# Keeping the normalized input as two fp16 parts, and forming queries and keys by three fp16 products each

**Profiler page.** One profiled execution on the slowest core, in us unless ns is written; L12 is line 12 of the kernel. 1 busy time (PEld: TensorE's weight loads), 2 busy tenths in 40 slices (PEclk: granted clock), 3 DMA queues, 4 the chain that ended last, 5 costly groups with the idle time before them and its releaser, 6 DMA issues. The chain is left out here.

```text
span 456.8 us, 14807 instructions
## 1 busy us (share of the span) xinstructions
PE 417.2 (91%) x4677; PEld 326.6 (71%) x4740; DVE 334.9 (73%) x853; ACT 331.5 (73%) x686; POOL 245.0 (54%) x299
## 2 busy tenths in 40 slices
PE   3888899999978899999999999999999999998874
PEld 2677788888854577777777777777777777776653
DVE  4064998888666678877878678886887768887773
ACT  2223466666642889889988898988998899987791
POOL 4023466666500456765667656775566656675512
PEclk9996999999997999999999999999999999999989
DMA  4704444444232232343333432324223242343011
GB/s 139 205 24 156 141 158 171 162 162 177 100 81 71 59 93 58 82 110 83 89 85 76 113 92 69 92 70 117 86 69 97 71 121 76 73 111 80 26 48 47
DMA packets 49399, 45.00 MB, mean 99 GB/s; under 512 B 5923, under 2 KB 38484, under 8 KB 49364
## 3 DMA queue, kind: packets, MB, share of 16 engines
q1 hardware_dynamic: 49364, 44.55, 34.0%
HBM read 11.80 MB, written 4.19 MB: 35 GB/s over the span
## 5 line engine op out<-in xcount | busy, mean ns | idle before, releaser
L458 POOL TENSOR_TENSOR big<-big 128x512 f16<-128x512 f32 x120 | 160.4, 1349 | 120.3 <-ACT big L539 117.3
L533 ACT ACTIVATE big<-bank,s_unit 128x512 f32<-128x512 f32 x192 | 131.4, 687 | 36.5 <-PE bank L1066 24.1
L782 DVE TENSOR_REDUCE neg_max<-bank 128x2 f32<-128x512 f32 (+1 forms) x192 | 130.0, 680 | 12.4 <-PE bank L1040 9.8
L539 ACT CAST big<-big 128x512 f16<-128x512 f32 x192 | 114.0, 613 | 0.0
L1038 PE MATMUL bank<-k_stack,q_stack 96*128 96x128 f16 (+1 forms) x512 | 74.9, 249 | 8.7 <-DVE neg_max L782 5.4
L1090 PEld LDWEIGHTS bank<-v_w,big 128*128 128x128 f16 x768 | 60.8, 96 | 10.9 <-issue 1.9
L1090 PE MATMUL bank<-v_w,big 128*128 128x33 f16 x768 | 65.3, 178 | 2.6 <-DVE big L775 2.6
L1092 PE MATMUL bank<-v_w,big 128*128 128x33 f16 x768 | 65.1, 177 | 0.0
L1091 PE MATMUL bank<-v_w,big 128*128 128x32 f16 x768 | 65.1, 177 | 0.0
L1091 PEld LDWEIGHTS bank<-v_w,big 128*128 128x128 f16 x768 | 59.5, 96 | 0.9
L775 DVE TENSOR_TENSOR big<-big 128x512 f16<-128x512 f32 x72 | 59.7, 838 | 0.3 <-ACT big L539 0.3
(11 more groups left out here) (152 smaller groups left out, 786.3 us busy)
## 6 DMA issues: line engine op xcount, KB each, us to landing
big<-big SPq DMA_DIRECT2D x32, 321.0 KB, 2.5
q_stack<-q_hi SPq DMA_DIRECT2D x64, 128.0 KB, 2.6
x_in<-L_attn_x SPq DMA_DIRECT2D x32, 128.0 KB, 2.2
q_stack<-q_lo SPq DMA_DIRECT2D x64, 64.0 KB, 2.2
x_in<-L_attn_x SPq DMA_DIRECT2D x16, 256.0 KB, 3.0
out<-zth SPq DMA_DIRECT2D x16, 256.0 KB, 3.1
v_w<-v_all SPq DMA_DIRECT2D x16, 132.0 KB, 2.1
k_stack<-k_parts SPq DMA_DIRECT2D x30, 64.0 KB, 2.1
```

Source lines behind the costliest of these rows:

```text
L458: nc.gpsimd.tensor_tensor(p_lo[:, b % 2, t, :], probs[:, t, :], p_hi[:, b % 2, t, :], ALU.subtract).then_inc(lo_rest, 1)
L533: nc.scalar.activation(probs[:, t, :], bank[4 + t % 2][:, :], ACT.Exp, scale=s_unit[:, 0, t // 3:t // 3 + 1]).then_inc(exp_ok, 1)
L539: nc.scalar.copy(p_hi[:, b % 2, t, :], probs[:, t, :]).then_inc(p_hi_ok, 1)
L782: nc.vector.tensor_reduce(neg_max[:, b % 2, blk, R * g + heads.start:R * g + heads.stop], bank[2 + u % 2][:, :].rearrange("p (h k) -> p h ...
```

**Starting point.**

| | before |
|---|---|
| time, median of 3 runs (lowest to highest) | 456.65 us (455.79 to 458.24) |
| profiled execution: time, span | 458.94 us, 456.8 us |
| granted TensorE clock, mean | 0.976 |
| busy: PE, PEld, DVE, ACT, POOL | 417.2, 326.6, 334.9, 331.5, 245.0 us |

**Task.**

```python
xn = _layernorm(x, axis=-1)                       # x: 32 x 256 x 128, f32
# s = attention(xn):
q = (x @ wq).reshape(Bq, Tq, N_KV, N_REP, HEAD_DIM)
k_lat = (x @ wk_down).reshape(Bq, Tq, N_KV, D_LAT)
v_lat = (x @ wv_down).reshape(Bq, Tq, N_KV, D_LAT)
k = jnp.einsum('bkhl,ld->bkhd', k_lat, wk_up)
scores = jnp.einsum('bqhrd,bkhd->bhrqk', q, k) * scale     # then the causal mask
probs = jax.nn.softmax(scores, axis=-1)                    # then @ v, @ wo
# g = silu(ffn(xn)), the expert chosen from the last token:
h = jax.nn.gelu(jnp.einsum('bsh,bhf->bsf', hidden_states, w1) + b1[sel][:, None, :], approximate=False)
reasoned = jnp.einsum('bsf,bfh->bsh', h, w2) + b2[sel][:, None, :]
out = reasoned @ Wo + bo
g = silu(hidden_states + 0.3 * out)
x = x + s * g
```

**Modification.** The kept copy of `xT`, one f32 array, becomes two fp16 arrays in the same bytes: ScalarE writes the rounded value, POOL subtracts it from `xT` and writes the remainder. The weights `A` and `wkd` are split likewise once, on DVE. Each f32 product for queries and keys becomes three fp16 products summed in PSUM: high by high, high weights by low input, low weights by high input. A new semaphore, `xT_rest`, says that the remainder is made; DVE waits for it before it overwrites `xT` two sequences later, and TensorE before it forms queries.

```diff
-        xnT_all = sb("xnT_all", [128, B, T])
+        x_store = sb("x_store", [128, B * T])
+        xnT_parts = x_store[:, :].bitcast(f16).rearrange("p (b i t) -> p b i t", b=B, i=2)
+        A_parts = sb("A_parts", [128, 2, H * L], f16)
+        wkd_parts = sb("wkd_parts", [128, 2, G * L], f16)
...
# POOL, step1, between the power of sequence s and the add of sequence s-4
+                b = s - 3
+                if live(b, looped):
+                    made = count(pool, b + o + 1, looped)
+                    pool.wait_ge(pool_const, 2)
+                    pool.wait_ge(xT_kept, made)
+                    own = xnT_parts[:, bass.ds(b + o, 1), :, :].rearrange("p o i t -> p (o i) t")
+                    nc.gpsimd.tensor_tensor(own[:, 1, :], xT[:, b % 2, :], own[:, 0, :], ALU.subtract).then_inc(xT_rest, 1)
...
# ScalarE, step1
-                    nc.scalar.copy(xnT_all[:, bass.ds(b + o, 1), :].rearrange("p o t -> p (o t)"), xT[:, b % 2, :]).then_inc(xT_kept, 1)
+                    nc.scalar.copy(xnT_parts[:, bass.ds(b + o, 1), 0, :].rearrange("p o t -> p (o t)"), xT[:, b % 2, :]).then_inc(xT_kept, 1)
...
# DVE, step1, ahead of the copy into xT
                         dve.wait_ge(xT_kept, b + o - 1)
+                        dve.wait_ge(xT_rest, b + o - 1)
...
# DVE, key_units (step 5); the same two operations follow for A in scaled_queries (step 9)
+                dve.wait_ge(kq_dve, 5)
+                nc.vector.tensor_copy(wkd_parts[:, 0, :], wkd[:, :]).then_inc(parts_step, 1)
+                dve.wait_ge(parts_step, 1)
+                nc.vector.tensor_tensor(wkd_parts[:, 1, :], wkd[:, :], wkd_parts[:, 0, :], ALU.subtract).then_inc(parts_step, 1)
...
# TensorE, step2
+                def products(at, weights, columns, b):
+                    mm(at, weights[:, 0, columns], xnT(b, 0), start=True, stop=False)
+                    mm(at, weights[:, 0, columns], xnT(b, 1), start=False, stop=False)
+                    return mm(at, weights[:, 1, columns], xnT(b, 0), start=False, stop=True)
...
-                    mm(k_bank(b, looped)[0:G * L, 0:T], wkd[:, :], xnT(b), start=True, stop=True).then_inc(k_ps, 1)
+                    products(k_bank(b, looped)[0:G * L, 0:T], wkd_parts, slice(0, G * L), b).then_inc(k_ps, 1)
...
                     for g in range(G):
-                        last = mm(bank[0][:, T * g:T * g + T], A[:, 128 * g:128 * g + 128], xnT(b), start=True, stop=True)
+                        last = products(bank[0][:, T * g:T * g + T], A_parts, slice(128 * g, 128 * g + 128), b)
```

More of the change, by code:

```diff
@@ L101, in layernorm_mla_attention_times_routed_ffn_gate @@
         b2o_row = flat[0:E, 4224:4224 + D]
-        flat2 = xnT_all[:, :, :].rearrange("p b t -> p (b t)")
+        flat2 = x_store[:, :]
         W2_sb = flat2[:, 0:2048].rearrange("p (e f h) -> p e f h", e=E, f=FB)
@@ L181, in layernorm_mla_attention_times_routed_ffn_gate @@
         eps_add, rstd_ok, xn_ok = sem("eps_add"), sem("rstd_ok"), sem("xn_ok")
-        xT_ps, xT_ok, xT_kept, xb_ok = sem("xT_ps"), sem("xT_ok"), sem("xT_kept"), sem("xb_ok")
+        xT_ps, xT_ok, xT_kept, xT_rest, xb_ok = sem("xT_ps"), sem("xT_ok"), sem("xT_kept"), sem("xT_rest"), sem("xb_ok")
         wsel_ld = [sem(f"wsel_ld{c}") for c in range(CYC)]
@@ L193, in layernorm_mla_attention_times_routed_ffn_gate @@
         s_ps, max_ok, mT_ps, m_row_ok = (sem(n) for n in ("s_ps", "max_ok", "mT_ps", "m_row_ok"))
-        kq_dve, kq_pe = sem("kq_dve"), sem("kq_pe")
+        kq_dve, kq_pe, parts_step = sem("kq_dve"), sem("kq_pe"), sem("parts_step")
         st_ps, exp_ok = sem("st_ps"), sem("exp_ok")
@@ L756, in scaled_queries @@
                 last.then_inc(kq_dve, 1)
+                dve.wait_ge(kq_dve, 13)
+                nc.vector.tensor_copy(A_parts[:, 0, :], A[:, :]).then_inc(parts_step, 1)
+                dve.wait_ge(parts_step, 3)
+                nc.vector.tensor_tensor(A_parts[:, 1, :], A[:, :], A_parts[:, 0, :], ALU.subtract).then_inc(parts_step, 1)
             for s in range(3, FIRST1):
@@ L980, in step2, with xnT @@
             def step2(s, o, w, looped):
-                def xnT(b):
-                    return xnT_all[:, bass.ds(b + o, 1), :].rearrange("p o t -> p (o t)")
+                def xnT(b, i):
+                    return xnT_parts[:, bass.ds(b + o, 1), i, :].rearrange("p o t -> p (o t)")
+                def products(at, weights, columns, b):
+                    mm(at, weights[:, 0, columns], xnT(b, 0), start=True, stop=False)
+                    mm(at, weights[:, 0, columns], xnT(b, 1), start=False, stop=False)
+                    return mm(at, weights[:, 1, columns], xnT(b, 0), start=False, stop=True)
                 def keys(b):
@@ L1001, in queries @@
                         pe.wait_ge(xT_kept, B - 1)
-                        pe.wait_ge(kq_dve, KQ_STEPS)
+                        pe.wait_ge(xT_rest, B - 1)
+                        pe.wait_ge(parts_step, 4)
                     for g in range(G):
-                        last = mm(bank[0][:, T * g:T * g + T], A[:, 128 * g:128 * g + 128], xnT(b), start=True, stop=True)
+                        last = products(bank[0][:, T * g:T * g + T], A_parts, slice(128 * g, 128 * g + 128), b)
                     last.then_inc(q_ps, 1)
@@ L1097, in step2 @@
                 if first:
+                    pe.wait_ge(xT_rest, B)
                     queries(s)
```

**After the run.** Slower: a run takes 2.7% more time than it did.

| | before | after |
|---|---|---|
| time, median (lowest to highest) | 457.44 us (455.79 to 459.30), 4 runs | 470.21 us (467.66 to 472.02), 4 runs |
| profiled execution: time, span | 458.94, 456.8 us | 471.67, 469.7 us |
| busy: PE, PEld, DVE, ACT, POOL | 417.2, 326.6, 334.9, 331.5, 245.0 us | 408.8, 324.0, 338.0, 329.8, 266.5 us |

The kernel before was run once more beside the changed one, so that its median here is of 4 runs. The ratio is 1.0274, with a 95% interval from 1.0202 to 1.0346: slower by 2.7%. TensorE's busy time fell by 8.4 us and POOL's rose by 21.5.

What follows compares the result with a forecast made beforehand. The prediction took the POOL-DVE ring to bound the first stage and nearly always busy TensorE the second; 457 + 16 (subtract) + 1 (weights) - 8 (second stage) = 466 us, between 459 and 473.

Steps and rivals of the forecast that it cites:

- The ring as the pace of the first stage: First stage: POOL and DVE hand work round with nothing idle except handovers, one pair of adds every 2.77 us, TensorE close behind.
- The size of the subtract: First stage, POOL, between power and add: about 0.6 us each, paid in full by 27 of 32 sequences, +16 us.
- The weights' splitting: Four short DVE operations on the weights: they add about 1 us.
- The second stage, the term that was too large: Second stage, TensorE nearly always busy: 0.3 us saved per sequence over 28 sequences, 8 us, if ScalarE follows.
- The failed step: Second stage, TensorE: each of a sequence's three products saves 0.10 us, all counted in full, 0.3 us per sequence.
- The rival named beforehand: First stage: POOL subtracts while waiting for the aggregation, second stage keeps its whole gain, 449 us; chance of faster 0.06.

**Why the prediction was right, and which term was too large.**

**The main cause.** The kernel became slower, 470.2 us against 457.4, because POOL's new subtract was put into the ring that sets the pace of the first stage. In that ring POOL adds into `xb`, DVE makes z from it and then aggregates the statistics of a later sequence, and POOL goes from these through variance and power to the next add. With the subtract between the power and the add, the adds are about 3.36 us apart (the subtracts, one in each step, go from 85.59 to 99.04 us in four steps) where they were 2.76, and POOL's wait for the statistics stayed at 0.83 us, for the work came on top of it. The first stage, from the first to the last add, takes 103.5 us where it took 86.0. With the subtract moved directly behind the add, where it fills that wait (0.20 us is left of it), the kernel took 458.2 us, the same as before (458.4 beside it, ratio 1.0016), and this stage 87.4 us. With the subtract left out it took 457.0 us, and the stage 87.2 us.

**The ring as the pace of the first stage.** The prediction read it from POOL's wait for the aggregation, 0.83 us, and from DVE's z following the add by 0.1 us. That was right, and the reading matters, because no engine's busy time showed it: TensorE was busy for 82.9 us of the 86.0 and POOL for 50.7. The Trainium skill, page Perfetto Trace Analysis, section Identifying the Most-Contended Engine: matmul busy time is no good measure of how near TensorE is to its limit, since matmuls are pipelined. This trace agrees: TensorE is 96% busy, and yet the order of POOL's operations decided.

**The size of the subtract.** It was forecast at 0.6 us, from half of a 128x512 subtract of 1.17 us, and paid by 27 sequences: 16 us. It measured 0.73 us at the median. But the adds moved apart by 0.60 us, and taking the subtract out gives back 103.5 - 87.2 = 16.3 us. That the forecast size met the price is partly luck, since the operation itself is 0.13 us longer. Records on POOL overlap in time by up to 0.17 us (the power from 88.39 us lasts 0.84, and the subtract starts at 89.06), so its duration there is not its cost; from its start to that of the next add it is 0.63 to 0.70 us. Half of a longer operation's time falls short: of the two subtracts, f32 less f16 into f16, the 128x512 took 1.17 us and the 128x256 0.73, which would leave about 0.30 us that does not shrink with the size (an estimate from these two medians). The Trainium skill, page GPSIMD Engine Reference, section 3.1, gives about 2.6 cycles per element for two inputs at 1.2 GHz, which for 256 elements is an estimate of 0.55 us; the trace has 0.73.

**The weights' splitting.** Forecast at 1 us. Its four operations took DVE 0.20, 0.22, 0.40 and 0.43 us, between 44 and 60 us, in the first stage. With the subtract left out this stage was 1.2 us longer than before, which is about the most that all the rest of the change can have cost there, by one profile of each; it was not taken apart further.

**The second stage, the term that was too large.** The prediction gave it 8 us: 0.3 us of TensorE's time for each of 28 sequences, on the ground that TensorE is nearly always busy. The products did shrink as forecast, the two groups of queries from 0.86 to 0.66 us. But the period, from one sequence to the next, fell only from 9.39 to 9.26 us, 0.13 us (DVE's product with the gate before; after, it starts at 296.71 and 305.97):

```profile
285.88 0.41 DVE L835 TENSOR_TENSOR xb<-bank,gate_all 128x256 f32<-128x256 f32 x1
295.27 0.41 DVE L835 TENSOR_TENSOR xb<-bank,gate_all 128x256 f32<-128x256 f32 x1
```

The stretch from first to last maximum fell by 1.6 us (2.7 us with the subtract moved behind the add). That is even less than 0.13 us a sequence, because two late steps grew: one took 10.58 us from 398.85 on where before had 9.37, and one 10.94 us from 428.84 on where before had 9.89. In the second the granted clock was 0.66 from 430 to 435 us; the first had 1.00, and its cause is open. The failed step is that each saved 0.1 us counts alike. Around the queries DVE works without a gap, on maxima, remainders and the gate, and the scores behind the queries need a bank of PSUM, where TensorE's products are summed, that the maxima free. The timeline of DVE in the changed kernel:

```profile
296.11 0.68 DVE L801 TENSOR_REDUCE neg_max<-bank 128x2 f32<-128x512 f32 x1
296.71 0.41 DVE L854 TENSOR_TENSOR xb<-bank,gate_all 128x256 f32<-128x256 f32 x1
297.04 0.67 DVE L801 TENSOR_REDUCE neg_max<-bank 128x2 f32<-128x512 f32 x1
297.64 0.67 DVE L823 TENSOR_TENSOR q_lo<-bank,q_hi 128x512 f16<-128x512 f32 x1
298.24 0.67 DVE L801 TENSOR_REDUCE neg_max<-bank 128x4 f32<-128x512 f32 x1
298.83 0.91 DVE L794 TENSOR_TENSOR big<-big 128x512 f16<-128x512 f32 x1
```

No idle time is noted ahead of any of them, and they follow each other at about their own lengths. So a TensorE that is done earlier with the queries waits longer for the maxima. From the start of the queries to the scores behind them it took 1.28 us where it had taken 1.27, although the queries themselves save 0.20. With only one product for each query group, 0.44 us less per sequence, the period stayed at 9.25 us and the matmuls waited 6.4 us for the maxima over 120 us.

At the keys it is the other way round. There DVE does wait in every step, for the keys that TensorE makes and ScalarE hands on, and that wait takes up what the products save. DVE's wait between 240 and 360 us, about 13 steps, before, after, and with only one product for the keys (us in total, times, longest):

```profile
DVE k_parts L810 <- ACT k_parts L577: 24.1, 13, 1.9
```

```profile
DVE k_parts L829 <- ACT k_parts L587: 22.3, 13, 1.8
```

```profile
DVE k_parts L829 <- ACT k_parts L587: 19.6, 13, 1.6
```

In each step that is 0.14 us less from before to after, and 0.21 us less again with one product for the keys, where the period fell to 9.03 us, by 0.23. With one product for each query group the wait stayed at 22.4 us. From the start of the keys to the scores behind them it took 0.58 us before (288.56 to 289.14) and 0.45 after (299.39 to 299.84): 0.13 us, as much as the period fell. So the gain that counted was that of the keys; the 0.20 us of the queries went into waits.

**The end.** From the last maximum to the end the kernel took 27.1 us where it took 25.7. The granted clock over this stretch was 0.78 after and 0.91 before. The three other kernels with the subtract (moved, with one query product, with one key product) have 27.2 us at 0.78 or 0.79 here, and the one without it 28.2 us at 0.74. The ends of both, before first (stretch in us, length, busy us and count of PE, PEld, DVE, ACT, POOL, granted clock, DMA share, GB/s):

```profile
445.00:450.00 5.00, 3.46 (x72) 3.09 (x72) 4.10 (x10) 1.82 (x4) 1.11 (x1) 1.00 0.20 56
450.00:456.80 6.80, 1.78 (x12) 1.39 (x12) 0.50 (x2) 0.59 (x1) 1.45 (x2) 0.92 0.13 39
```

```profile
455.00:460.00 5.00, 3.42 (x74) 3.13 (x71) 3.94 (x8) 2.48 (x5) 1.27 (x1) 0.76 0.20 56
460.00:465.00 5.00, 3.72 (x16) 3.05 (x16) 0.84 (x3) 0.59 (x1) 0.73 (x1) 0.50 0.00 0
465.00:469.70 4.70, 0.65 (x4) 0.35 (x2) 0.42 (x1) 0.00 (x0) 0.72 (x1) 0.50 0.20 56
```

After, TensorE was at its level of 1.2 GHz (0.50) for the last 9.7 us; before, the clock was nearly full there, behind about the same work. It had fallen earlier there, to 0.86 and 0.80 from 435 to 445 us, where the changed kernel had 1.00 from 435 to 455. Why it fell at another time was not tested, and there is only one profile of before; that the clock is what made the end 1.4 us longer is not shown either.

**The sum.** The forecast of 466 us lay 4 us below the measured 470.2, and that is partly luck. The first stage came to 17.5 us where subtract and weights were forecast at 17. But the second stage gained 1.6 us instead of 8, and the end cost 1.4 that the forecast did not name. In the two profiles this is partly made up by a set-up that was 2.8 us shorter, which varies by itself, and by 1.6 us less between the last add and the first maximum.

**The rival named beforehand,** that the ring hides the subtract and the time is 449 us (457 less the 8 of the second stage, without the 1 us for the weights): hiding it takes another place in POOL's program. There the wait does hide it, and the time was 458, not 449, because the second stage gains 2.7 us and not 8, and the first stage is 1.4 us and the end 1.5 us longer than before.

**What to carry to other kernels.**

Where two engines hand work round in a ring, follow the ring once through the timeline before adding work to one of them: a wait in it that looks like slack can be the other engine's part of the ring, and here only work placed behind the hand-over ran inside that wait. Here the place of one 0.7 us operation within the same engine's program decided 12 us. And count time saved on a busy engine only where another engine waits for what it makes, and not where it goes on to wait itself; a small cut at the keys counted in full, a larger one at the queries not at all.

**What was not expected of the hardware.**

The f32 product of 256 columns took 0.43 us and the fp16 one 0.11, so three fp16 products cost 0.33 us, three quarters of one f32 product (granted clock 1.00); this was forecast and came out. Not expected was the granted clock at the end: 0.78 or 0.79 over the last 27 us in the four kernels with fp16 products and the subtract, and 0.74 over the last 28 in the one without the subtract, against 0.91 in the one profile of the kernel before. The stretch was 1.4 to 2.5 us longer in them; the reason is open.
